# Graph attention in float32: sums over sources in halves of a tile's columns, a ring of twelve places, and later queries kept in DRAM

### What is the reference?

```python
h = relu(layernorm(x))                                   # x is 2048 x 256
hs = layer_norm(h, ln1); ht = layer_norm(h_target, ln1)
q = (ht @ Wq + bq).reshape(T, H, HD) / sqrt(HD)
k = (hs @ Wk + bk).reshape(S, H, HD); v = (hs @ Wv + bv).reshape(S, H, HD)
logits = where(edge_mask[None] != 0, einsum('thd,shd->hts', q, k), -1e30)
probs = softmax(logits, axis=-1)
ctx = einsum('hts,shd->thd', probs, v).reshape(T, D)
ht = layer_norm(ht + ctx @ Wo + bo, ln2)
return x + ht + gelu(ht @ W1) @ W2                       # W1 256 x 1024, W2 1024 x 256
```

### Which lines change?

In each of the tiles that TensorE sums, the sum is made in two halves of 256 columns, the first behind the tile's own context and the second behind the next tile's. `close` of a group comes after the second tile of the next group. The ring has 12 places for 8. Two places of queries are held in SBUF, chunks 2 and 3 are staged in tiles that share their memory with `context`, stored to DRAM with the others before attention's first context is copied out, and loaded again one chunk ahead. ScalarE copies the context out one exponential later, and the sums three later. Some tiles of the later stages lie elsewhere in SBUF. The core of the diff:

```diff
-RING = 8
+RING = 12
...
+        q_hi[0] = sb("q_hi0", [P, GROUPS, CHUNK], F32R, att)
...
+            q_hi_staged = [sb(f"q_hi_staged{i}", [P, GROUPS, CHUNK], F32R, first_group) for i in range(NCH - 2)]
...
+            def keep_queries(c):
+                sp.wait_ge(q_lo_out, GROUPS * (c + 1))
+                for saved, made_at in zip((q_hi_saved, q_lo_saved), queries_made(c)):
+                    sp.dma_start(saved[:, :, cols_of(c)], made_at[:].bitcast(F32)).then_inc(q_kept, 16)
+
+            def load_queries(c):
+
+                sp.wait_ge(scored, GT * (c - 1))
+                sp.wait_ge(q_kept, 32 * NCH)
+                for saved, place_of in ((q_hi_saved, q_hi), (q_lo_saved, q_lo)):
+                    sp.dma_start(place_of[c % 2][:].bitcast(F32), saved[:, :, cols_of(c)]).then_inc(q_again, 16)
...
+            for c in (2, 3, 0, 1):
+                keep_queries(c)
...
-                if c == 1:
-                    sp.wait_ge(q_lo_out, GROUPS * NCH)
-                    keep_queries(q_hi_saved, q_hi, q_hi_last)
+                if c and c < LAST:
+                    load_queries(c + 1)
...
                 act.wait_ge(context_done, G + 1)
+                if G == 0:
+                    act.wait_ge(q_kept, 32 * NCH)
...
-                if u % UG == 0 and u:
+                if u % UG == 1 and u > 1:
                     evacuate_context(u // UG - 1)
-                if u % UG == 2 and u > 2:
+                if u % UG == 5 and u > 5:
                     evacuate_sums(u // UG - 1)
...
-                hi, lo = queries_at(c)
+                if c >= 2 and k % GT == 0:
+                    pe.wait_ge(q_again, 32 * (c - 1))
+                hi, lo = q_hi[c % 2], q_lo[c % 2]
...
-            def sum_weights(k):
+            def sum_weights(k, half):
+
+
                 c, g, i = place(k)
                 G = c * GROUPS + g
+                ts = slice(half * CHUNK // 2, (half + 1) * CHUNK // 2)
                 first = i == TAKEN[0]
-                if first and G:
+                if first and G and not half:
                     pe.wait_ge(sums_out, G)
                 for j in range(PER):
-                    mm = pe.matmul(acc[HD * j:HD * j + HD, 1, :], ones[:],
-                                   probs[:, (PAIRS * k + j // 2) % RING, j % 2, :], start=first, stop=False)
-                mm.then_inc(used, 1)
+                    mm = pe.matmul(acc[HD * j:HD * j + HD, 1, ts], ones[:],
+                                   probs[:, (PAIRS * k + j // 2) % RING, j % 2, ts],
+                                   start=first and not half, stop=False)
+                if half:
+                    mm.then_inc(used, 1)
...
                 weigh(k)
-                if k % ST not in ADDED:
-                    sum_weights(k)
-                if k % ST == ST - 1:
-                    close(k // ST)
+                if k and (k - 1) % ST in TAKEN:
+                    sum_weights(k - 1, 1)
+                if k % ST in TAKEN:
+                    sum_weights(k, 0)
+                if k % ST == 1 and k > ST:
+                    close(k // ST - 1)
+            sum_weights(NT - 1, 1)
+            close(NCH * GROUPS - 1)
```

More of the change, by code:

```diff
@@ L45, in graph_attention @@
     LAST = NCH - 1
-    EARLY = LAST * CHUNK
     ADDED = [0, 1, 3, 5, 7, 9, 11, 13]
@@ L120, in graph_attention @@
         with ExitStack() as late:
-            yT_hi = sb("yT_hi", [P, DC, CHUNK], F32R, late)
-            yT_lo = sb("yT_lo", [P, DC, CHUNK], F32R, late)
+            w1_lo = sb("w1_lo", [P, DC, FF], F32R, late)
+            w2_lo = sb("w2_lo", [P, FC, D], F32R, late)
         maskT = sb("maskT", [P, 2, ST, CHUNK], BF16)
@@ L137, in graph_attention @@
             w1_hi = sb("w1_hi", [P, DC, FF], F32R, late)
-            w1_lo = sb("w1_lo", [P, DC, FF], F32R, late)
             w2_hi = sb("w2_hi", [P, FC, D], F32R, late)
[L140 to L143, removed]
+        q_hi, q_lo = [None, None], [None, None]
+        q_hi[0] = sb("q_hi0", [P, GROUPS, CHUNK], F32R, att)
+        q_lo[0] = sb("q_lo0", [P, GROUPS, CHUNK], F32R, att)
         adj_raw = sb("adj_raw", [P, 2, S], BF16, att)
-        q_hi_last = sb("q_hi_last", [P, GROUPS, CHUNK], F32R, att)
-        q_lo_last = sb("q_lo_last", [P, GROUPS, CHUNK], F32R, att)
+        q_hi[1] = sb("q_hi1", [P, GROUPS, CHUNK], F32R, att)
+        q_lo[1] = sb("q_lo1", [P, GROUPS, CHUNK], F32R, att)
         with ExitStack() as early:
@@ L172, in graph_attention @@
             slow_beta = sb("slow_beta", [P, D], F32, slow)
+        with ExitStack() as first_group:
+            q_hi_staged = [sb(f"q_hi_staged{i}", [P, GROUPS, CHUNK], F32R, first_group) for i in range(NCH - 2)]
+            q_lo_staged = [sb(f"q_lo_staged{i}", [P, GROUPS, CHUNK], F32R, first_group) for i in range(NCH - 2)]
         context = sb("context", [P, GROUPS, S], F32, att)
+        with ExitStack() as late:
+            yT_hi = sb("yT_hi", [P, DC, CHUNK], F32R, late)
+            yT_lo = sb("yT_lo", [P, DC, CHUNK], F32R, late)
+            yT = [sb(f"yT{i}", [P, DC, CHUNK], F32, late) for i in range(2)]
         probs = sb("probs", [P, RING, 2, CHUNK], F32, att)
@@ L223, in graph_attention @@
         q_kept = sem("q_kept")
+        q_again = sem("q_again")
         kept = sem("kept")
@@ L313, in cols_of, with queries_made @@
             return slice(c * CHUNK, (c + 1) * CHUNK)
[L315 to L318, removed]
+        def queries_made(c):
+            return (q_hi[c], q_lo[c]) if c < 2 else (q_hi_staged[c - 2], q_lo_staged[c - 2])
         def packed(saved, c):
@@ L377, in spread_inverse @@
                                  ).then_inc(inverses_in, 16)
-            def keep_queries(saved, early, last):
-                sp.dma_start(saved[:, :, 0:EARLY], early[:].bitcast(F32)).then_inc(q_kept, 16)
-                sp.dma_start(saved[:, :, EARLY:S], last[:].bitcast(F32)).then_inc(q_kept, 16)
+            def keep_queries(c):
[7 more added lines that the diff above has]
+                    sp.dma_start(place_of[c % 2][:].bitcast(F32), saved[:, :, cols_of(c)]).then_inc(q_again, 16)
             for c in range(2):
@@ L428, in _ @@
                     sp.dma_start(v_saved, V[:]).then_inc(kept, 16)
-                if c == 1:
-                    keep_queries(q_lo_saved, q_lo, q_lo_last)
             store_sums(LAST, 1)
@@ L444, in _ @@
             sp.wait_ge(ht_kept, 16)
-            sp.wait_ge(q_kept, 16 * 4)
+            sp.wait_ge(q_kept, 32 * NCH)
             general = load_flag(sp, "sp")
@@ L628, in queries_hi @@
                     act.wait_ge(q_projected, GROUPS * c + g + 1)
-                    nc.scalar.activation(queries_at(c)[0][:, g, :], (acc if c == 0 else slot[1 + c % 2])[:, g, :],
+                    nc.scalar.activation(queries_made(c)[0][:, g, :], (acc if c == 0 else slot[1 + c % 2])[:, g, :],
                                          ACT.Identity, bias=qbias[:, g:g + 1]).then_inc(q_hi_out, 1)
@@ L705, in split_weights @@
                     act.wait_ge(scored, GT * LAST)
-                    act.wait_ge(q_kept, 16 * 4)
+                    act.wait_ge(q_kept, 32 * NCH)
                     nc.scalar.copy(w1_hi[:], w1_raw).then_inc(w1_hi_made, 1)
@@ L873, in queries_lo @@
             def queries_lo(c):
-                hi, lo = queries_at(c)
+                hi, lo = queries_made(c)
                 for g in range(GROUPS):
```

### Where does the old version spend its time?

One profiled execution on the slowest core, in us unless ns is written; L12 is line 12 of the kernel. 1 busy time (PEld: TensorE's weight loads), 2 busy tenths in 40 slices (PEclk: granted clock), 3 DMA queues, 4 the chain that ended last, 5 costly groups with the idle time before them and its releaser, 6 DMA issues.

```text
span 535.1 us, 9575 instructions
## 1 busy us (share of the span) xinstructions
PE 476.6 (89%) x3846; PEld 228.0 (43%) x3846; DVE 425.0 (79%) x633; ACT 389.7 (73%) x459; POOL 312.0 (58%) x153
## 2 busy tenths in 40 slices
PE   0698977999999999999999999999999979999995
PEld 0365632333333233323323333333234658888884
DVE  4868659988988998988988998998897796765252
ACT  4556868898898898898898897888997434446250
POOL 1000006997997998998998988999997160000000
PEclk9999998999999999999999999999999998999999
DMA  8987269042532683822742500060000101202021
GB/s 261 238 180 137 40 196 351 8 73 43 198 57 45 72 229 63 213 41 41 76 86 40 81 2 1 9 193 1 2 2 1 42 0 40 75 6 80 0 80 42
DMA packets 51051, 44.77 MB, mean 84 GB/s; under 512 B 35326, under 2 KB 45980, under 8 KB 50492
## 3 DMA queue, kind: packets, MB, share of 16 engines
q1 hardware_dynamic: 48496, 35.20, 25.3%
q0 software_dynamic: 2480, 8.92, 9.8%
q10 hardware_dynamic: 28, 0.01, 0.0%
HBM read 29.83 MB, written 14.81 MB: 83 GB/s over the span
## 4 chain that ended last, share of the span: by engine, by line
PE 61%; DVE 21%; ACT 12%; issue 4%; DMA 1%; ACTq 0%; DVEq 0%
PE slot L1287 15%; DVE probs L965 15%; PE acc L1302 10%; PE acc L1317 8%; ACT probs L689 6%; PE slot L1203 4%; ACT maskT L637 3%; PE acc L1399 3%; PE acc L1401 3%; PE acc L1400 3%; PE slot L1384 2%; PE slot L1386 2%; PE slot L1385 2%; PE slot L1346 2%; PE slot L1222 2%
## 5 line engine op out<-in xcount | busy, mean ns | idle before, releaser
L965 DVE SCALAR_TENSOR_TENSOR probs<-maskT,slot 128x1024 f32<-128x1024 bf16 x256 | 297.9, 1217 | 32.2 <-PE slot L1287 32.2
L689 ACT ACTIVATE probs<-probs 128x1024 f32<-128x1024 f32 x256 | 262.9, 1054 | 30.2 <-DVE probs L965 21.1
L512 POOL TENSOR_TENSOR added_up<-added_up,probs 128x1024 f32<-128x1024 f32 x96 | 228.0, 2396 | 14.6 <-ACT probs L689 14.2
L1302 PE MATMUL acc<-probs,V 128*32 128x512 f32 x1024 | 137.0, 607 | 2.0 <-ACT probs L689 0.8
L1317 PE MATMUL acc<-probs,ones 128*32 128x512 f32 x512 | 66.6, 592 | 0.0
L509 POOL TENSOR_TENSOR added_up<-probs 128x1024 f32<-128x1024 f32 x16 | 38.0, 2394 | 46.5 <-ACT probs L689 46.5
L1287 PE MATMUL slot<-q_hi,k_hi 32*128 32x512 f32 x384 | 48.7, 497 | 17.4 <-DVE probs L965 16.5
L1287 PEld LDWEIGHTS slot<-q_hi,k_hi 32*128 32x128 f32 x384 | 18.5, 182 | 100.9 <-DVE probs L965 97.9
L747 ACT ACTIVATE g_full<-slot 128x512 f32<-128x512 f32 x32 | 19.2, 600 | 50.4 <-issue 31.2
L1302 PEld LDWEIGHTS acc<-probs,V 128*32 128x32 f32 x1024 | 20.3, 108 | 50.4 <-ACT probs L689 27.9
L1287 PE MATMUL slot<-q_lo,k_hi 32*128 32x512 f32 x384 | 38.9, 393 | 0.0
(11 more groups left out here) (133 smaller groups left out, 559.1 us busy)
## 6 DMA issues: line engine op xcount, KB each, us to landing
adj_raw<-in_adj POOLq DMA_DIRECT2D x16, 512.0 KB, 5.0
xs<-in_x SPq DMA_DIRECT2D x4, 512.0 KB, 7.1
htn<-in_L_gnn_h_target SPq DMA_DIRECT2D x4, 512.0 KB, 7.4
ht_saved<-htn SPq DMA_DIRECT2D x1, 2048.0 KB, 6.8
k_hi_saved<-k_hi SPq DMA_DIRECT2D x1, 2048.0 KB, 8.6
k_lo_saved<-k_lo SPq DMA_DIRECT2D x1, 2048.0 KB, 12.4
v_saved<-V SPq DMA_DIRECT2D x1, 2048.0 KB, 9.4
inverse<-inverse_saved SPq DMA_DIRECT2D x8, 256.0 KB
```

What stands on the lines that cost most here:

```text
L512: nc.gpsimd.tensor_tensor(added_up[:, pair], added_up[:, pair], at(i), ALU.add).then_inc(added, 1)
L689: nc.scalar.activation(p, p, ACT.Exp).then_inc(exped, 1)
L965: nc.vector.scalar_tensor_tensor(out=probs[:, u % RING], in0=m, scalar=MASKED if c else CEILING, in1=slot[u % SLOTS][:], op0=ALU.add, op1= ...
L1302: mm = pe.matmul(acc[HD * j:HD * j + HD, 0, :], V[:, i, h * HD:(h + 1) * HD], probs[:, (PAIRS * k + j // 2) % RING, j % 2, :], start=(i == 0),
```

### What were the times without the change?

| | before |
|---|---|
| time, median of 3 runs | 537.82 us |
| profiled execution, its own time | 536.88 us |
| its span | 535.1 us |
| TensorE (PE) busy | 476.6 us, 89% |
| VectorE (DVE) busy | 425.0 us, 79% |
| ScalarE (ACT) busy | 389.7 us, 73% |
| GpSimd (POOL) busy | 312.0 us, 58% |
| mean granted TensorE clock | 0.992 |
| DMA | 44.77 MB, mean 84 GB/s |

### Faster or slower?

The kernel now needs 3.0% less time.

| | before | after |
|---|---|---|
| time, median of 4 runs | 538.57 us (537.18 to 541.37) | 522.6 us (521.69 to 524.08) |
| ratio, 95% interval | | 0.970 (0.9651 to 0.9748) |
| profiled execution: time, span | 536.88, 535.1 us | 521.9, 520.2 us |
| start of the first scores | 78.50 us | 78.03 us |
| from the first to the last tile's scores | 329.76 us | 314.99 us |

A forecast was written before the change was run, and what follows sets the result against it. TensorE was taken to set attention's pace only every second step, with four coupled engines near 95% afterwards. Groups fall from 41.3 to 39.0 us, 18 us over eight, less 5 taken back: 525 us, range 519 to 531.

The forecast's parts named there:

- The pace of an ordinary step: In attention, a light step's pure work of 1.97 us plus 0.45 to 0.5 for half a sum, about 2.4 us.
- the pure work of a light step: In attention, a step with scores and context alone: 2.30 us less 0.33 of idle TensorE, giving 1.97 us.
- A group's end: In attention, two steps per group, one with the close and one with two halves, take about 2.85 us.
- The share taken back: In attention, 5 us of the 18 us gain would not come, as four coupled engines run near 95%.
- ScalarE's mask work: In attention, it makes context wait now and then; no size of its own, named before the 5 us taken back.
- The gain at best: In attention, a group falls from 41.3 to 39.0 us, a gain of 2.3, or 18 us over eight groups.
- GpSimd's late start: In attention, fourteen adds start some 4 us later in a group, ending about 3 us before the twelve-place ring would block.
- The way to slower: In attention, a half costs a whole sum: most steps 2.76 us or more, group 45 us, some 567 us; slower 0.04.

### Why was the prediction right?

The forecast was 525 us, 519 to 531; the changed kernel took 522.6 us for 538.57, a ratio of 0.970 (0.9651 to 0.9748).

**The main cause.** Halving TensorE's sums is what made the kernel faster. With the halves alone in the old kernel the time was 527.3 us beside 538.0; with whole sums in the changed kernel it was 534.5 us. Before, steps alternated between 2.30 us, of which TensorE idled 0.33 waiting for VectorE, and 2.76 us, behind which VectorE waited 0.41 us for TensorE. With half a sum in each, an ordinary step of either kind takes 2.33 us and neither engine waits. That is also the floor: VectorE's masks alone take 298.7 / 128 = 2.33 us per step. In attention, from the first to the last tile's scores, the halves alone took 319.5 us for 329.8: 10.3 of the 14.8 us.

**The second part.** Splitting a group's end into two steps of 2.76 us, by closing two tiles into the next group, gives the rest. With the close and the copies back at their old places, and halves, ring and queries as changed, attention took 319.3 us for 315.0; the group's end was one step of 4.05 us. Close and copies were moved together, so what the copies do by themselves is not shown. The later close needs the deeper ring: with eight places and all else changed the kernel took 541.2 us, slower than before. The ring's depth and the queries' trip through DRAM that pays for it gain nothing by themselves: attention took 319.3 us with them and 319.5 without.

**The pace of an ordinary step** was forecast as the pure work of a light step (scores and context alone), 1.97 us, plus 0.45 to 0.5 for a half. That makes 2.42 to 2.47 us; the forecast called it about 2.4 and reckoned with 2.38, for which it gave no working. With 2.42 to 2.47 its own sum would have come to 529 to 534 us, so the nearness of 525 is in part luck. Measured is 2.33 us. Both terms were too large. A half adds 0.43 us, the difference between steps with one and with two (2.33 and 2.76), and 1.90 is left for scores and context. The 1.97 held the context's matmuls up to their recorded end, and what follows can start before that: in a step of the changed kernel the context begins at 218.15 us and is recorded as 1.07 us long, and the sum begins at 219.03.

**A group's end** was forecast as two steps of 2.85 us; both take 2.76.

**The share taken back.** The forecast reckoned a gain of 18 us at best and took back 5 us of it for four coupled engines. Both were too small. A group without stalls takes 14 x 2.33 + 2 x 2.76 = 38.1 us, 3.2 under the 41.3 reckoned before, or 25 us over eight groups; attention became 14.8 us shorter, so some 10 us did not come. The forecast named ScalarE's mask work as one reason, and it is the largest. Its twelve pieces turned steps of 2.33 us into 2.91 us; with that work cut to 128 columns all twelve fell back to 2.33, so it costs 12 x 0.58 = 7.0 us. Before, the same work fell mostly into slack and made six steps 0.2 to 0.3 us longer. A page of the Trainium skill bears on it, Perfetto Trace Analysis, section Optimizing Scalar/DVE Operations: "If Scalar/Vector aren't saturated, but are causing bubbles on other engines, breaking up instructions may allow work to be completed sooner." No run here splits this work. The gain at best was forecast 7 us too small and the share taken back 5 us too small; the two misses nearly cancel, which is why 525 lay so near.

**One stall was not forecast.** The sums are now copied out later, and VectorE inverts them at a fixed place. Once it had to wait for them; the timeline of the changed kernel:

```profile
249.73 0.64 SPq L372 DMA_DIRECT2D sums<-sums_saved  x1
...
252.93 0.19 DVE L959 TENSOR_REDUCE largest<-sums 128x1 f32<-128x32 f32 x1 [1.11 <-DMA sums<-sums_saved]
...
255.91 0.51 PE L1304 MATMUL slot<-q_hi,k_hi 32*128 32x512 f32 x4 [1.61 <-DVE probs L980]
```

The step took 4.01 us for 2.33. The two other inversions in attention made steps of 2.79 and 2.91 us, so the three cost 2.7 us; before, each cost 0.1 us. Not all of it is the later copy: with the halves alone in the old kernel, the copies at their old places, each inversion already made a step of 2.81 to 2.83 us. About 0.5 us of each stall is thus slack that is gone, and the wait of 1.11 us comes on top once.

**GpSimd's late start** was forecast rightly in its kind: some 4 us later, and about 3 us to spare before the ring blocks. Its first add, of the first pair, starts 5.3 us after the scores of the group's third tile, for 1.0 before. In the changed kernel it ends at 208.17 + 2.4 = 210.6 us; the mask that reuses its place follows the scores begun at 212.58 by 1.03 us, so at 213.6, which leaves 3.0 us. The second pair is tighter: its add ends at 208.17 + 4.75 = 212.9 us, and its place is wanted one mask of 1.17 us later, at 214.8, which leaves 1.9 us. No mask of the changed kernel waited for GpSimd. The forecast spoke of the end of all fourteen adds; the least room is at the first two.

**The way to slower**, that a half costs as much as a whole, fell. In the old kernel with the halves alone, three halves in a row show 1.48 us of matmuls and one shows 0.61, so each further half takes (1.48 - 0.61) / 2 = 0.435 us. In the old kernel a whole sum is followed by the next matmuls 0.86 us after it began:

```profile
414.68 1.04 PE L1317 MATMUL acc<-probs,ones 128*32 128x512 f32 x8
415.54 1.04 PE L1302 MATMUL acc<-probs,V 128*32 128x512 f32 x8
```

By the Trainium skill, TensorE: Matmul & The Clock Gate, section Back-to-back issue gap, the gap of an isolated matmul at 2.4 GHz is its columns at that clock plus about 2.5 ns, which makes the gap at 256 columns, as an estimate, 0.51 of that at 512. The trace agrees: 0.435 is 0.51 of 0.86, and what is fixed in a matmul is too small to be told from the rounding.

### What carries over to other kernels?

Where two engines take turns waiting for each other, look at single steps: busy shares of 93% and 90% in attention hid that one kind of step was bound by the one and the next by the other. A lump of matmuls in every second step can be cut by columns and spread where, as here, a half costs half of the whole. A step evened out has no slack left, so side work that cost 0.3 us at most before costs 0.6 after, and a consumer that is made to start later must be followed to the first buffer it frees, not the last.

### What did the runs show of the hardware?

256-column matmuls in four column groups cost half of 512-column ones: 0.435 us for 0.86, so a sum in halves takes twice the instructions and twice the weight loads for the same time. PEld went from 228.0 to 244.7 us busy without lengthening a step: one with two halves takes 2.76 us like one with a whole sum. With the queries stored to DRAM and loaded again the DMA moved 46.95 MB for 44.77, and that left no mark on attention: 319.3 us with it and 319.5 without.

At the start of attention the granted clock fell. Between 78 and 100 us it was 0.92 in the old kernel's execution and 0.84 in the changed one's, and the first four matmuls of a tile's scores were recorded as 0.80 us long at 83.17 us, for 0.51 later. It was 0.84 too with the halves alone, with the queries kept in SBUF, so the queries' stores are not needed for it. What brings it is not shown.
